# Image 0 in fewer, wider pieces; absolute sums and tops of two weight blocks moved ahead; late stores issued by ScalarE

## The chip, the cores and the metric

The kernel runs on all 8 NeuronCores of one Trainium2 chip, four images on each core. Nothing is exchanged between cores. The metric is the device time of the slowest core in microseconds; lower is better. Engine names in the profile: PE is TensorE, DVE is VectorE, ACT is ScalarE, POOL is GpSimd, SP is SyncE, which only issues transfers.

## The reference

The input x has 32 images of 512 channels and 56 x 56 pixels. The layer normalises x in 32 groups of 16 channels, makes attention vectors from the pooled result, and applies a 1 x 1 convolution whose weights are mixed for each image:

```python
g = group_norm(x)                                   # 32 groups, per image
h = relu(batch_norm(mean(g, pixels) @ fc_w.T))      # 32 hidden units
ch, fl = sigmoid(h @ ch_w.T + ch_b), sigmoid(h @ fl_w.T + fl_b)
kn = softmax(h @ kn_w.T + kn_b)                     # 4 kernels
agg = einsum('bk,koc->boc', kn, weight)             # 512 x 512 per image
y = einsum('bchw,boc->bohw', g * ch, agg) * fl
out = x + batch_norm(y)
```

## The kernel before, in words

**Tiling.** Channels lie in four tiles of 128 partitions. An image has 3136 pixels, cut into 7 chunks of 448; a core has 28 chunks, f = 0 to 27. The ring `x_ring` holds 14 chunks (two images); a chunk is loaded into it, its result is added in place, it is stored from there, and its slot is then loaded with chunk f + 14.

**Products.** For each chunk and each of four output blocks TensorE accumulates 12 matmuls of 128 x 128 by 448: high and low float16 halves of weights and pixels (high x high, high x low, low x high), over seven banks of PSUM. ScalarE normalises the pixels (`norm`), makes the high halves (`split` on ScalarE) and drains the banks (`evacuate`); VectorE makes the low halves (`split` on VectorE) and the statistics of chunks to come (`stats`); POOL adds the drained result to the ring (`add`). Chunks 5 and 6 are drained by VectorE instead, with the add in the same instruction (`merge`).

**Order.** Every engine runs an order written out by hand, with semaphores between them. For each coming image b + 1, the loop over chunks has fixed places: statistics of the last chunks, `channel_means`, `group_mean`, `group_var` on VectorE, ln and exp on ScalarE (`guess`), `pool_means` on VectorE, `hidden` on TensorE inside chunk n = 3 of the present image, logits, exponentials, mixing of the weights, their high and low halves. From image 1 on `guess` stands at tile 0 of chunk n = 3, that is in chunks 10 and 17.

**Start.** SyncE issues 17 pieces of image 0 (`PIECES`: tile, first chunk, end chunk), the first 72 KB of the parameters behind the second piece, the other 326 KB behind the last, then eight pieces of the weights (512 KB each, two for each block of outputs), then chunk 7 and later ones. VectorE takes the statistics piece by piece. ScalarE then does `guess(0)` and the sums of absolute weights (`absolute_sum`; parts 0, 1 are the halves of block 0, parts 2, 3 those of block 1), from which TensorE and VectorE find a scale for each block: `block_row` turns the sums, VectorE's `block_top` takes the maximum, TensorE's `block_top` spreads it, `block_unit` and `block_scale` make the scale. VectorE mixes block 0 in two halves (front, rear), TensorE mixes block 1 by diagonal matrices (`kdiag`, L742 and L1079). Before the mixing TensorE runs matmuls on ones whose result nobody reads (`keep_awake`, L969).

**Queues.** SyncE issues all loads and stores, in the order of its loop (L317 to L326): wait for the results of chunk f, store f, wait until a store has landed, load f + 14. Up to f = 4 (`LATE`) it waits for the store before the last, from then on for the one just issued:

```python
for done in [f - 1] * (1 <= f <= LATE) + [f] * (f >= LATE):
    if done + RING < TOTAL:
        sp.wait_ge(chunk_out[done % RING], 16)
        load(done + RING)
```

## Time and profile before

| | |
|---|---|
| median of 3 runs | 304.77 us (302.05 to 305.69) |
| profiled execution | 306.27 us |
| span of its slowest core (core 3) | 304.5 us |
| spans of the cores | 298.9 to 304.5 us |
| PE busy | 270.5 us (89%), 1422 matmuls |
| ACT busy | 222.9 us (73%) |
| DVE busy | 215.2 us (71%) |
| POOL busy | 153.0 us (50%) |
| moved | 56.24 MB, mean 185 GB/s |

Spans are counted from the first to the last instruction of a core; the time of an execution also has what lies around them. In the profile a row names the line of the kernel, the engine, the operation and the tile written and read. A note in brackets behind a row is the idle time of that engine just before, and what ended it.

### The profile page before, as it was taken

How to read it: one execution, taken by the hardware profiler on the slowest of the kernel's cores; microseconds unless marked ns; L12 is line 12 of the kernel's file. 1: busy time of each engine (PE TensorE's matmuls, PEld its weight loads, DVE VectorE, ACT ScalarE, POOL GpSimd, SP SyncE). 2: the span in 40 equal slices, each digit the busy share in tenths (PEclk: the TensorE clock that was granted, in tenths of full speed). 3: DMA queues.
4: the chain of work that ended last, by engine and by line, in shares of the span. 5: the costliest groups of instructions: out<-in, count | busy, mean ns of one | idle time of the engine just before them, and what ended most of it. 6: DMA issues, size and time to landing. Idle time of an engine off the chain costs nothing.

```text
span 304.5 us, 4004 instructions; the slowest of 8 cores (298.9 to 304.5 us)
## 1 busy us (share of the span) xinstructions
PE 270.5 (89%) x1422; PEld 140.6 (46%) x1422; DVE 215.2 (71%) x348; ACT 222.9 (73%) x311; POOL 153.0 (50%) x116
## 2 busy tenths in 40 slices
PE   0004999999999999995999999999999999999996
PEld 0003544555555555552455555555555555555554
DVE  2788798999889999758799869647798332222202
ACT  1002998999699978774695999778995998777740
POOL 0200000599472045564269687656399776565450
PEclk9999999999999999999899999999999999999999
DMA  7999927998946854766675677411312333333314
GB/s 173 314 322 331 327 105 178 300 342 249 371 134 163 237 156 171 214 180 175 202 226 214 210 253 229 156 64 58 123 40 80 123 121 121 123 122 121 123 68 174
DMA packets 29972, 56.24 MB, mean 185 GB/s; under 512 B 1280, under 2 KB 27392, under 8 KB 29952
## 3 DMA queue, kind: packets, MB, share of 16 engines
q1 hardware_dynamic: 29952, 55.99, 57.8%
q8 instruction: 11, 0.18, 0.2%
q14 instruction: 9, 0.07, 0.1%
HBM read 30.29 MB, written 25.69 MB: 184 GB/s over the span
## 4 chain that ended last, share of the span: by engine, by line
PE 80%; DMA 10%; DVE 4%; SPq 2%; issue 1%; ACT 1%; POOL 0%; DVEq 0%; ACTq 0%
PE product L1033 12%; PE product L1038 11%; PE product L1017 11%; PE product L1042 11%; PE product L1019 11%; PE product L1018 11%; DMA x_ring<-x 7%; DMA out<-x_ring 3%; SPq L303 2%; PE product L1058 2%; PE product L1063 2%; PE product L1053 2%; PE product L969 1%; PE product L1009 1%; PE product L1007 1%
## 5 line engine op out<-in xcount | busy, mean ns | idle before, releaser
L952 POOL TENSOR_TENSOR x_ring<-x_ring,y 128x448 f32<-128x448 f32 x100 | 149.8, 1517 | 117.9 <-ACT y L366 117.2
L366 ACT ACTIVATE y<-product,out_bias,out_scale 128x448 f32<-128x448 f32 x100 | 71.4, 719 | 28.3 <-PE product L1019 19.3
L715 DVE TENSOR_TENSOR x_lo<-x_norm,x_hi 128x1792 f16<-128x1792 f32 x27 | 61.3, 2271 | 43.4 <-ACT x_hi L357 43.4
L347 ACT ACTIVATE x_norm<-x_ring,norm_bias,norm_scale 128x448 f32<-128x448 f32 x108 | 80.5, 751 | 0.0
L1018 PE MATMUL product<-x_lo,w_hi 128*128 128x448 f16 x200 | 70.9, 355 | 0.0
L1019 PE MATMUL product<-x_hi,w_lo 128*128 128x448 f16 x200 | 70.9, 355 | 0.0
L1017 PE MATMUL product<-x_hi,w_hi 128*128 128x448 f16 x200 | 70.9, 355 | 0.0
L517 DVE BATCH_NORM_STATS2 chunk_stats<-x_ring 128x6 f32<-128x448 f32 x84 | 45.5, 609 | 5.0 <-DMA x_ring<-x 5.0
L357 ACT ACTIVATE x_hi<-x_norm 128x1792 f16<-128x1792 f32 x26 | 44.1, 1696 | 0.8
L1033 PE MATMUL product<-x_hi,w_hi 128*128 128x448 f16 x200 | 42.3, 355 | 0.0
L1042 PE MATMUL product<-x_lo,w_hi 128*128 128x448 f16 x200 | 41.9, 352 | 0.0
L1038 PE MATMUL product<-x_hi,w_lo 128*128 128x448 f16 x200 | 41.9, 352 | 0.0
L969 PE MATMUL product<-ones 128*128 128x256 f16 x30 | 5.5, 359 | 26.9 <-DVE mean_var L537 26.9
L1033 PEld LDWEIGHTS product<-x_hi,w_hi 128*128 128x128 f16 x200 | 19.8, 99 | 18.8 <-issue 0.9
L1017 PEld LDWEIGHTS product<-x_hi,w_hi 128*128 128x128 f16 x200 | 20.0, 100 | 18.2 <-issue 0.2
L1019 PEld LDWEIGHTS product<-x_hi,w_lo 128*128 128x128 f16 x200 | 19.7, 98 | 18.5 <-issue 0.4
L1018 PEld LDWEIGHTS product<-x_lo,w_hi 128*128 128x128 f16 x200 | 19.7, 98 | 18.1 <-issue 0.2
L1038 PEld LDWEIGHTS product<-x_hi,w_lo 128*128 128x128 f16 x200 | 19.6, 98 | 18.3
L1042 PEld LDWEIGHTS product<-x_lo,w_hi 128*128 128x128 f16 x200 | 19.6, 98 | 18.3
L691 DVE SCALAR_TENSOR_TENSOR mixed_weight<-weight,exp_logits,mixed_weight 128x2048 f32<-128x2048 f32 x9 | 25.1, 2792 | 1.2 <-ACT mixed_weight L426 1.0
L526 DVE BATCH_NORM_STATS2 chunk_stats<-x_ring 128x6 f32<-128x448 f32 x28 | 15.9, 614 | 8.4 <-DMA x_ring<-x 8.4
L372 ACT ACTIVATE ln_var<-var_eps 128x4 f32<-128x4 f32 x4 | 0.8, 202 | 25.7 <-DVE var_eps L578 25.7
(119 smaller groups left out, 200.1 us busy)
## 6 DMA issues: line engine op xcount, KB each, us to landing
out<-x_ring SPq DMA_DIRECT2D x27, 896.0 KB, 4.6
x_ring<-x SPq DMA_DIRECT2D x21, 896.0 KB, 7.3
x_ring<-x SPq DMA_DIRECT2D x11, 448.0 KB, 10.5
weight<-wt SPq DMA_DIRECT2D x8, 512.0 KB, 16.0
x_ring<-x SPq DMA_DIRECT2D x6, 224.0 KB, 12.4
out<-x_ring SPq DMA_DIRECT2D x3, 224.0 KB, 2.0
params<-par SPq DMA_DIRECT2D x1, 326.0 KB, 14.0
out<-x_ring SPq DMA_DIRECT2D x2, 112.0 KB, 1.7
```

The source lines that it names most:

```text
L347: ins = nc.scalar.activation(xn[:, f % 2, t], ring(f)[:, t], ACT.Identity, bias=nbias[:, b % 2, t:t + 1], scale=nscale[:, b % 2, t:t + 1])
L357: nc.scalar.activation(xhi[:, f % 2], xn[:, f % 2], ACT.Copy).then_inc(hi_ready, 1)
L366: nc.scalar.activation(y[:, place(f) % 2, t], acc[k % BANKS][:, 0:COLS], ACT.Identity, bias=obias[:, t:t + 1], scale=oscale[:, f // CHUNKS ...
L517: ins = nc.vector.bn_stats(bst[:, f // CHUNKS % 2, t, f % CHUNKS], ring(f)[:, t])
L715: nc.vector.tensor_tensor(lo_of(f), norm_of(f), hi_of(f), ALU.subtract).then_inc(lo_ready, 1)
L952: nc.gpsimd.tensor_tensor(ring(f)[:, t], ring(f)[:, t], y[:, place(f) % 2, t], ALU.add).then_inc(add_done, 1)
L1017: nc.tensor.matmul(bank(f, o), whi[:, b % 2, o, t], hi, start=(t == 0), stop=False)
L1018: nc.tensor.matmul(bank(f, o), whi[:, b % 2, o, t], lo, start=False, stop=False)
L1019: ins = nc.tensor.matmul(bank(f, o), wlo[:, b % 2, o, t], hi, start=False, stop=(t == CT - 1))
L1033: nc.tensor.matmul(bank(f, o), whi[:, b % 2, o, t], hi_of(f)[:, t], start=(t == 0), stop=False)
L1038: nc.tensor.matmul(bank(f, o), wlo[:, b % 2, o, t], hi_of(f)[:, t], start=False, stop=False)
L1042: ins = nc.tensor.matmul(bank(f, o), whi[:, b % 2, o, t], lo_of(f)[:, t], start=False, stop=(t == CT - 1))
```

## The change

1. Image 0 comes in 11 pieces instead of 17, up to four chunks wide, and the parameters in one transfer of 398 KB, behind tile 2 and ahead of tile 3. POOL's chain on the parameters waits for it.
2. ScalarE does the absolute sums of block 0 ahead of `guess(0)`, and those of block 1 right behind it; the exponentials follow, those of the kernels first.
3. VectorE computes the logits of kernels and channels in two steps, takes the tops of blocks 0 and 1 right behind them, and makes `kdiag` ahead of the sigmoids. TensorE turns the sums and spreads the tops of both blocks ahead of the mixing of block 1; 16 and 8 matmuls on ones instead of 18 and 12.
4. Stores of chunks 4 to 26 are issued by ScalarE, at tile 0 of the next chunk, behind its drain and its `norm`. SyncE keeps stores 0 to 3 and the tail, and loads f + 14 as soon as store f has landed.

```diff
--- before.py
+++ after.py
@@ -63,7 +63,6 @@
     HALF = CT // 2
     front, rear, whole = slice(0, HALF), slice(HALF, CT), slice(0, CT)
     where, n_par = columns(CT)
-    early_par = where["bn_m"][1]
 
     x_d = x.rearrange("b (t p) n -> b p t n", p=P)
     out_d = out.rearrange("b (t p) n -> b p t n", p=P)
@@ -208,7 +207,7 @@
         MERGED = [CHUNKS - 2, CHUNKS - 1]
         PLAIN = [f for f in range(LAST) if f not in MERGED]
 
-        LATE = 4
+        EARLY_STORES = 4
 
         def place(f):
 
@@ -221,8 +220,7 @@
         ABS_OF = [[j for j, (block, _) in enumerate(ABS_PARTS) if block == o] for o in range(CT)]
 
 
-        piece_in = [sem(f"piece_in_{j}") for j in range(5 * CT)]
-        early_params_in = sem("early_params_in")
+        piece_in = [sem(f"piece_in_{j}") for j in range(3 * CT)]
         params_in = sem("params_in")
         weight_in = [sem(f"weight_in_{j}") for j in range(2 * CT)]
         chunk_in = [sem(f"chunk_in_{k}") for k in range(RING)]
@@ -290,8 +288,8 @@
         NORM_AHEAD, SPLIT_AHEAD = 2, 1
 
 
-        PIECES = [(0, 0, 1), (0, 1, 3), (0, 3, 5), (0, 5, 7), (1, 0, 2), (1, 2, 4), (1, 4, 6), (1, 6, 7),
-                  (2, 0, 1), (2, 1, 3), (2, 3, 5), (2, 5, 7), (3, 0, 2), (3, 2, 4), (3, 4, 5), (3, 5, 6), (3, 6, 7)]
+        PIECES = [(0, 0, 1), (0, 1, 3), (0, 3, 7), (1, 0, 4), (1, 4, 7), (2, 0, 4), (2, 4, 7),
+                  (3, 0, 3), (3, 3, 5), (3, 5, 6), (3, 6, 7)]
 
         @block.sync
         def _(sp):
@@ -301,9 +299,8 @@
             for j, (t, n, end) in enumerate(PIECES):
                 cols = slice(n * COLS, end * COLS)
                 sp.dma_start(xs[:, 0, t, cols], x_d[0, :, t, cols]).then_inc(piece_in[j], 16)
-                if j == 1:
-                    sp.dma_start(pa[:, 0:early_par], par[:, 0:early_par]).then_inc(early_params_in, 16)
-            sp.dma_start(pa[:, early_par:], par[:, early_par:]).then_inc(params_in, 16)
+                if (t, end) == (2, CHUNKS):
+                    sp.dma_start(pa[:, :], par[:, :]).then_inc(params_in, 16)
             for j in range(2 * CT):
                 sp.dma_start(w[:, j // 2, j % 2], wt[:, j // 2, j % 2]).then_inc(weight_in[j], 16)
             load(CHUNKS)
@@ -314,16 +311,15 @@
                 sp.wait_ge(mm_done, products)
                 load(f)
 
-            for f in range(LAST):
-                if f in MERGED:
-                    sp.wait_ge(merge_done, CT * (MERGED.index(f) + 1))
-                else:
-                    sp.wait_ge(add_done, CT * (place(f) + 1))
-                sp.dma_start(out_d[f // CHUNKS, :, :, pixels(f)], ring(f)).then_inc(chunk_out[f % RING], 16)
-                for done in [f - 1] * (1 <= f <= LATE) + [f] * (f >= LATE):
-                    if done + RING < TOTAL:
-                        sp.wait_ge(chunk_out[done % RING], 16)
-                        load(done + RING)
+            for f in range(EARLY_STORES):
+                sp.wait_ge(add_done, CT * (f + 1))
+                sp.dma_start(out_d[0, :, :, pixels(f)], ring(f)).then_inc(chunk_out[f], 16)
+                if f:
+                    sp.wait_ge(chunk_out[f - 1], 16)
+                    load(f - 1 + RING)
+            for f in range(EARLY_STORES - 1, TOTAL - RING):
+                sp.wait_ge(chunk_out[f], 16)
+                load(f + RING)
             for j, (t, first, end) in enumerate(TAIL):
 
                 sp.wait_ge(tail_done[j], 1)
@@ -366,6 +362,14 @@
                 nc.scalar.activation(y[:, place(f) % 2, t], acc[k % BANKS][:, 0:COLS], ACT.Identity, bias=obias[:, t:t + 1],
                                      scale=oscale[:, f // CHUNKS % 2, t:t + 1]).then_inc(evac_done, 1)
 
+            def store(f):
+
+                if f in MERGED:
+                    act.wait_ge(merge_done, CT * (MERGED.index(f) + 1))
+                else:
+                    act.wait_ge(add_done, CT * (place(f) + 1))
+                act.dma_start(out_d[f // CHUNKS, :, :, pixels(f)], ring(f)).then_inc(chunk_out[f % RING], 16)
+
             def guess(b):
 
                 act.wait_ge(var_ready, b + 1)
@@ -441,13 +445,13 @@
             nc.scalar.activation(ln_all[:, :], v_all[:, :], ACT.Ln).then_inc(bn_guess_ready, 1)
             act.wait_ge(bn_guess_ready, 1)
             nc.scalar.activation(r_all[:, :], ln_all[:, :], ACT.Exp, scale=-0.5).then_inc(bn_guess_ready, 1)
-            guess(0)
             absolute_sum(0)
             absolute_sum(1)
+            guess(0)
             absolute_sum(2)
-            channel_exponentials(1, CH)
+            absolute_sum(3)
             kernel_exponentials(0)
-            absolute_sum(3)
+            channel_exponentials(2, CH)
             first_hi(0, 0)
             first_hi(0, 1)
             first_whi(0, front)
@@ -464,7 +468,7 @@
             for t in range(CT):
                 norm(1, t)
             first_whi(3, whole)
-            channel_exponentials(2, FL)
+            channel_exponentials(3, FL)
             for t in range(CT):
                 norm(2, t)
             split(2)
@@ -488,11 +492,13 @@
                                              bias=obias[:, t:t + 1]).then_inc(tail_biased, 1)
                     if f >= 1 and f + NORM_AHEAD < TOTAL:
                         norm(f + NORM_AHEAD, t)
+                    if f > EARLY_STORES and t == 0:
+                        store(f - 1)
                     if b + 1 < B:
                         if (n, t) == at["guess"]:
                             guess(b + 1)
                         if (n, t) == at["exp"]:
-                            channel_exponentials(b + 3, slice(KERNELS, HEADS))
+                            channel_exponentials(b + 4, slice(KERNELS, HEADS))
                             kernel_exponentials(b + 1)
                         if (n, t) == at["mix"]:
                             first_mix(b + 1)
@@ -725,34 +731,32 @@
             pool_means(0)
             dve.wait_ge(bn_ready, 1)
             hidden_units(0)
-            logits(slice(KN.start, CH.stop))
+            logits(KN)
             kernel_max(0, 1)
-
-
-
+            logits(CH)
             block_top(0)
-            sigmoid_sums(CH, 1)
-            after()
-            sigmoids(CH)
+            block_top(1)
             dve.wait_ge(ksum_ready, 1)
-            dve.wait_ge(weight_in[0], 16)
-            after()
-            norm_scale(0)
             dve.wait_ge(params_in, 16)
             nc.vector.tensor_tensor(kdiag[:, :, :], p_("ident").unsqueeze(1).to_broadcast([P, KERNELS, P]),
                                     ez[:, KN].unsqueeze(2).to_broadcast([P, KERNELS, P]),
                                     ALU.mult).then_inc(kdiag_ready, 1)
+            sigmoid_sums(CH, 1)
+            dve.wait_ge(weight_in[0], 16)
             step(first_mix(0, 0, front))
             after(1)
-            norm_bias(0)
-            after()
-            step(first_mix(0, 1, front))
+            sigmoids(CH)
             block_unit(0)
             after(1)
+            norm_scale(0)
+            step(first_mix(0, 1, front))
+            after(1)
+            norm_bias(0)
+            block_scale(0)
+            after()
             step(first_mix(0, 2, front))
+            block_unit(1)
             after(1)
-            block_scale(0)
-            after()
             first_mix(0, 3, front).then_inc(first_mix_ready, 1)
 
             def block_weights_in(o):
@@ -767,16 +771,14 @@
 
             dve.wait_ge(weight_in[1], 16)
             step(first_mix(0, 0, rear))
-            block_top(1)
+            after(1)
+            block_scale(1)
             after()
             step(first_mix(0, 1, rear))
             after()
             step(first_mix(0, 2, rear))
-            block_unit(1)
-            after(1)
+            after()
             first_mix(0, 3, rear).then_inc(first_mix_ready, 1)
-            after()
-            block_scale(1)
 
             block_weights_in(2)
             step(first_mix(2, 0, whole))
@@ -893,7 +895,7 @@
                         if (n, t) == at["logits"]:
                             hidden_units(b + 1)
                             logits(slice(0, HEADS))
-                            kernel_max(b + 1, b + 3)
+                            kernel_max(b + 1, b + 4)
                         if (n, t) in at["mix"]:
                             mix_kernel(b + 1, 1 + at["mix"].index((n, t)))
                         if (n, t) == at["split"]:
@@ -920,7 +922,7 @@
                 pool.wait_ge(bn_order, done[0])
 
 
-            pool.wait_ge(early_params_in, 16)
+            pool.wait_ge(params_in, 16)
             nc.gpsimd.tensor_scalar(v_all[:, :], pa[:, where["bn_v"][0]:where["abn_v"][1]], BN_EPS, None,
                                     ALU.add).then_inc(bn_vars_ready, 1)
             pool.wait_ge(bn_guess_ready, 2)
@@ -941,7 +943,6 @@
             step(nc.gpsimd.tensor_tensor(hbias[:, :], p_("abn_b"), hbias[:, :], ALU.subtract))
             after()
             nc.gpsimd.tensor_tensor(obias[:, :], p_("bn_b"), obias[:, :], ALU.subtract).then_inc(bn_ready, 1)
-            pool.wait_ge(params_in, 16)
             nc.gpsimd.tensor_tensor(fca[:, :, :], p_("fc").rearrange("p (t a) -> p t a", t=CT),
                                     arow[:, :].unsqueeze(1).to_broadcast([P, CT, HIDDEN]),
                                     ALU.mult).then_inc(fca_ready, 1)
@@ -1066,11 +1067,13 @@
             pe.wait_ge(const_ready, 1)
             pe.wait_ge(params_in, 16)
             pe.wait_ge(means_ready, 1)
-            keep_awake(18)
+            keep_awake(16)
             hidden(0)
             block_row(0)
-            keep_awake(12)
+            block_row(1)
+            keep_awake(8)
             block_top(0)
+            block_top(1)
 
             pe.wait_ge(kdiag_ready, 1)
             pe.wait_ge(weight_in[2], 16)
@@ -1078,10 +1081,6 @@
             for k in range(KERNELS):
                 ins = nc.tensor.matmul(mix_p[:, :].rearrange("p (h c) -> p h c", h=2), kdiag[:, k], w[:, 1, :, k],
                                        start=(k == 0), stop=(k == KERNELS - 1))
-                if k == 0:
-                    block_row(1)
-                if k == 2:
-                    block_top(1)
             ins.then_inc(block_mixed, 1)
             high(0, 0)
             weight_low(0, 0)
```

## Rows read from the trace of the kernel before

**Rows 1.** The page: busy tenths of TensorE in 40 equal slices of core 3's span.
```profile
PE   0004999999999999995999999999999999999996
```
**Rows 2.** Cores: span and mean granted TensorE clock.
```profile
core 3: 304.5 us, clock 0.994
...
core 7: 300.7 us, clock 1.000
```
**Rows 3.** Waits of PE, core 3: us in total, times, longest us.
```profile
PE product L969 <- DVE mean_var L537: 26.9, 1, 26.9
PE small L964 <- DVE fc_sums L603: 3.5, 1, 3.5
```
**Rows 4.** Waits of PE, core 7.
```profile
PE small L964 <- DVE fc_sums L603: 0.8, 1, 0.8
```
**Rows 5.** Timeline of core 3, start: start us, us, engine, line, operation, tiles.
```profile
23.45 2.89 DVE L526 BATCH_NORM_STATS2 chunk_stats<-x_ring 128x6 f32<-128x448 f32 x5 [0.27 <-DMA x_ring<-x]
...
26.46 0.45 POOL L945 TENSOR_TENSOR fc_scaled<-params,abn_scale 128x128 f32<-128x128 f32 x1 [15.58 <-DMA params<-par]
...
28.58 0.20 ACT L372 ACTIVATE ln_var<-var_eps 128x4 f32<-128x4 f32 x1 [20.60 <-DVE var_eps L578]
...
30.16 1.06 ACT L394 ACTIVATE y<-weight 128x1024 bf16<-128x1024 f32 x1
...
31.13 0.19 ACT L394 ACTIVATION_READ_ACCUMULATOR y<-weight 128x1 f32 x1
31.34 0.19 DVE L608 TENSOR_TENSOR hidden<-small,hidden_bias 128x32 f32<-128x32 f32 x1 [0.80 <-PE small L964]
...
33.34 0.69 DVE L742 TENSOR_TENSOR y<-params,exp_logits 128x512 f32<-128x512 f32 x1
...
34.33 0.48 DVE L675 SCALAR_TENSOR_TENSOR mixed_weight<-weight,exp_logits,mixed_weight 128x256 f32<-128x256 f32 x1
...
34.40 1.41 ACT L402 ACTIVATE w_hi<-x_ring,norm_bias,norm_scale 128x448 f16<-128x448 f32 x2
...
38.64 0.51 ACT L420 ACTIVATE w_hi<-mixed_weight,weight_scale 128x256 f16<-128x256 f32 x1 [0.89 <-DVE weight_scale L669]
...
39.99 0.93 PE L1058 MATMUL product<-w_hi,w_lo 128*128 128x448 f16 x4 [0.16 <-DVE w_lo L682]
```
**Rows 6.** Windows of core 3: busy us by engine, PEclk, DMA share, GB/s.
```profile
5.00:10.00 5.00, 0.00 (x0) 0.00 (x0) 2.31 (x4) 0.47 (x2) 1.83 (x8) 1.00 0.91 261
15.00:20.00 5.00, 0.00 (x0) 0.00 (x0) 4.33 (x9) 0.00 (x0) 0.00 (x0) 1.00 1.00 332
```
**Rows 7.** Timeline of PE, core 3, start.
```profile
26.86 4.00 PE L969 MATMUL product<-ones 128*128 128x256 f16 x18 [26.86 <-DVE mean_var L537]
...
31.89 1.49 PE L969 MATMUL product<-ones 128*128 128x256 f16 x12
...
35.67 1.98 PE L1079 MATMUL product<-weight,y 128*128 128x512 f32 x4
```
**Rows 8.** Timeline of SyncE's issues, core 3 (L306 params, L299 loads, L322 stores).
```profile
12.35 1.22 SPq L306 DMA_DIRECT2D params<-par  x1
...
93.49 7.28 SPq L299 DMA_DIRECT2D x_ring<-x  x2
...
120.68 0.37 SPq L299 DMA_DIRECT2D x_ring<-x  x1
121.09 0.51 SPq L322 DMA_DIRECT2D out<-x_ring  x1
131.00 0.37 SPq L299 DMA_DIRECT2D x_ring<-x  x1
```
**Rows 9.** Timeline of DVE, core 3: the first statistics of image 3.
```profile
137.31 2.21 DVE L517 BATCH_NORM_STATS2 chunk_stats<-x_ring 128x6 f32<-128x448 f32 x4 [3.37 <-DMA x_ring<-x]
```
**Rows 10.** Timeline of core 3 in chunk 17: pooled vector of image 3.
```profile
206.93 0.22 DVE L588 TENSOR_TENSOR newton<-rstd_guess 128x4 f32<-128x4 f32 x1 [5.19 <-ACT rstd_guess L374]
...
209.35 0.30 PEld L964 LDWEIGHTS small<-fc_sums,ones 128*128 128x128 f32 x2 [0.48 <-DVE fc_sums L603]
```

More of the change, by code:

```diff
@@ L744, in _ @@
                                     ALU.mult).then_inc(kdiag_ready, 1)
+            sigmoid_sums(CH, 1)
+            dve.wait_ge(weight_in[0], 16)
             step(first_mix(0, 0, front))
             after(1)
-            norm_bias(0)
-            after()
-            step(first_mix(0, 1, front))
+            sigmoids(CH)
             block_unit(0)
             after(1)
-            step(first_mix(0, 2, front))
+            norm_scale(0)
+            step(first_mix(0, 1, front))
             after(1)
+            norm_bias(0)
             block_scale(0)
             after()
+            step(first_mix(0, 2, front))
+            block_unit(1)
+            after(1)
             first_mix(0, 3, front).then_inc(first_mix_ready, 1)
```

## The prediction

> **What bounds the kernel now.** I read the busy shares over time first. TensorE is idle for four slices and then full to the end, but for one slice near 140 us [rows 1]. So the time is when the products start, plus the stalls among them, plus a tail. The table of cores gives the slowest core 304.5 us at a mean clock of 0.994 and core 7 300.7 us at 1.000 [rows 2]. TensorE's waits say which stalls there are: it waits 26.9 us for the statistics of image 0, and later once 3.5 us for the pooled vector of image 2 [rows 3]; on core 7 that wait is 0.8 us [rows 4]. A clock of 0.994 over 304.5 us is 1.8 us lost, and it fell right behind the long stall. Without stall and loss core 3 would need 304.5 - 3.5 - 1.8 = 299.2 us and core 7 300.7 - 0.8 = 299.9 us. I take 299.9 as the slowest core without stalls, and work from there. Around the span lie 306.27 - 304.5 = 1.8 us. The profiled execution is 1.5 us above the median of 304.77; since cores differ by their stall, I take the median to be an execution with less of it.
>
> **The start.** The timeline of core 3 [rows 5] gives the chain: last statistics of image 0, ln and exp of the variance (28.58), pooled vector, hidden units on VectorE (31.34), first normalised pixels (34.40), rear half of block 0's weights (38.64), and at 39.99 the first product with low weights, from which on TensorE is full.
>
> - Transfers. Eleven pieces replace seventeen, and 398 KB of parameters in one transfer now lie ahead of tile 3, where 72 KB lay there before and 326 KB behind the last piece. In steady state the engines move 332 GB/s, from 5 to 10 us only 261 at a share of 0.91 [rows 6]. So the last piece lands 334,000 B / 332 GB/s = 1.0 us later; wider pieces also leave VectorE three statistics behind when they land, 0.5 us at 0.58 each (five in 2.89) less what was behind before. What the wide pieces give back of the ramp is not shown: at least nothing; at most twice the deficit of that window, 2 x 5 x (1 - 261/332) = 2.1 us, for 0 to 10 us. I take 0.7, near the idle share (0.09 x 5 = 0.45, and a little for the first window), since issuing was well ahead of the moving.
> - The two absolute sums ahead of ln and exp. This is the largest term. All bytes ahead of weight piece 0 are the same as before, so it lands as before: the parameters had landed by 26.46, and 524 KB take 1.6 us each, so piece 1 is in between 29.6 and 30.1 (the second sum ran at 30.16). I take 29.9. That sum then takes 1.06 + 0.19, so ScalarE gets to ln at 31.1 where it was there at 28.58: +2.5 us. The statistics' own delay, 1.0 + 0.5, gives 30.1 and is hidden under this; were the weights a microsecond earlier, it would be next.
> - From the hidden units on. Logits in two steps, two tops, and the kernel maximum cost about what the one wider step, one top and the sigmoids cost: the diagonal matrices stay 2.0 us behind the hidden units. They take 0.69 (33.34). Before, the bias followed one mix; now a mix, three small ones and a second mix of 0.48 lie between, some 0.9 us more, so that the first normalised pixels come 4.0 us behind the hidden units, 3.1 before (31.34 to 34.40). But the pace was set by the rear half, 7.3 us behind (38.64), where VectorE had waited for the second top among TensorE's mixing. With tops 0 and 1 done beforehand it goes: 4.0, two tiles 1.4, front half 0.5, two tiles 1.4 on ScalarE is 7.2. So 0.1 us of 2.5 comes back: +2.4. On TensorE the rows and tops leave the mixing of block 1 (0.5 us each matmul, 1.98 for four [rows 7]); it ends 6.9 us behind the hidden units, ahead of the 7.7 at which the rear half is ready, and costs nothing.
> - POOL's chain waits for the parameters, which now land behind tile 2: 1.6 MB of tile 3 at 332 GB/s are 4.8 us, so near 22. Its fourteen small instructions, at 0.45 at most [rows 5], and two of ScalarE, idle then, end before 29, ahead of the pooled vector at 32. Free.
>
> Start: +2.4 - 0.7 = +1.7 us.
>
> **The stores.** Before, SyncE's queue held all: store f, wait until it landed, load f + 14, store f + 1. So the loads come at 93.49 (two, 17 behind store 4), 120.68, 131.00, and each store stands right behind a load [rows 8]. Load 21, issued at 131.00, is what VectorE waits for until 137.31, 3.4 us [rows 9], and that becomes the 3.5 us of TensorE. After: load 17 needs only store 3 and leaves before store 4, store 4 and load 18 have the engines to themselves, and ScalarE issues store 7 at its place in chunk 8, about 119.3, in place of 121.09 and ahead of load 20. If store 7 lands 9 us later, load 21 is issued at 128 and lands near 134.5, where VectorE would need it at 133.9. The base of 299.9 is without stall and without loss of clock; I put 0.2 us of stall back on the slowest core.
>
> What ScalarE pays: 23 issues. The price on this engine is not shown; SyncE's issues take 0.37 to 0.51 us, 1.22 where the queue was full [rows 8]. I take 0.45, as these queues are short. In most chunks ScalarE waits over 1 us for TensorE, and the issue is free. It is not free where it stands ahead of ln and exp for the next image, in chunks 10 and 17: at 206.93 VectorE has waited 5.2 us for that exp, and the weights load behind it waits for the pooled vector by 0.48 us [rows 10]. There is no slack, so each issue goes through: 2 x 0.45 = +0.9 us. Store 5 also waits on ScalarE for VectorE's merge, and the high weights of image 1 are queued behind it; I count nothing, since VectorE is itself late for their low halves.
>
> **The sum.** 299.9 + 1.7 + 0.2 + 0.9 = 302.7, and 1.8 around it: 304.5 us, against 306.27 profiled and 304.77 in the median. The change gives up at the start and before the exps nearly what it gains at the stall.
>
> **Rivals.**
> - The ramp closes: wide pieces give 2.1 us instead of 0.7, and the first weights are in with the variance. Start +0.3, time 303.1, down to 302.4 if core 3's 299.2 is the base, and to 301.5 if the issues ahead of the exps are free too. For it: the ramp at 261 GB/s. Against: the share is 0.91 there, so engines were mostly busy. Chance 0.18.
> - Slower: TensorE's clock. Sixteen warming matmuls end at about 31.5, the hidden units come only at 33.2, and eight follow in place of twelve. Eighteen took 4.00 us, 0.22 each, the 1.2 GHz level; the twelve later 1.49, 0.12 each, the 2.4 GHz level, with hardly a gap between [rows 7]. If the clock is at its lower level when the mixing of block 1 starts, its eight matmuls take up to 4 us more, of which about 2 before it rises again; 0.8 of them are hidden under the rear half. The limit is the 0.8 us. The products start 1.2 to 3 us later: 305.7 to 307.5, slower than before. The Trainium skill, TensorE: Matmul & The Clock Gate (What's actually happening), says that the half-rate state is the default and activity lifts it, which the eighteen slow matmuls agree with. Chance 0.16.
> - The stores bring nothing: loads and stores wait for bytes, not for a queue. Each store took 9 to 10 us from issue to the next load [rows 8]. Then core 3 keeps its stall and clock loss: 304.5 + 1.7 + 0.45 + 1.8 = 308.4 us. The Trainium skill (Trainium Kernel Development and Optimization, Key Constraints) speaks for this: transfers of all queues run on the same 16 engines, and issuing from several engines saves only issue time. By that rule the separate queue is worth nothing; but here the order of issue changes too, and other cores show 0.8 us [rows 4] with the same queue. Chance 0.12.
> - Something not listed, to either side: 0.06.
>
> **The numbers.** The forecast has 0.48, with its own range 303.0 to 305.8 (ramp 2.1 to 0, issue 0.37 to 1.2). The range 301.5 to 307.5 takes in the first two rivals and leaves out the third and most of the last. A measurement of this kernel tells about 2% from no change, 6.1 us: below 298.7 or above 310.9. Faster asks for all stalls gone and a start 3 us earlier, 0.04; slower for the third rival and more, 0.05; the rest, 0.91, lies within.
>
> **What would show it.** Ln of image 0 on ScalarE near 30.4 behind two absolute sums, the second waiting for its weights; hidden units near 33.1; first low-weight product near 41.7; in chunks 10 and 17 TensorE waits 0.4 to 0.6 us each for the pooled vector on every core; load 21 issued near 129 and no long wait of VectorE for it; clock 1.00 on all cores. The prediction falls if weight piece 1 lands before 29, if the mixing of block 1 takes over 5 us, or if the wait for load 21 stays at 3 us.

## The result, and the profile after

The changed kernel is a little slower: the ratio of its time to that of the kernel before, on one chip, is 1.0042 with a 95% interval of 1.0022 to 1.0061. The medians of 22 executions each are 305.33 us after and 303.44 us before; some executions, three of the 22 after among them, and all executions in ten of the eighteen later runs, fell where the clock of a die or of the whole chip was lowered for most of the kernel, and no ratio uses them. The ratio makes +1.3 us of the 303.44; the two medians lie 1.9 us apart. The forecast was 304.5 us, 0.3 below the 304.77 known then; the kernel before has a median 1.3 us lower than that in these 22 executions. So the time came out near and the direction did not.

The table of cores of the changed kernel (span, mean granted clock of TensorE), to be read against [rows 2]:

```profile
core 0: 303.4 us, clock 1.000
core 1: 300.6 us, clock 1.000
core 2: 300.0 us, clock 1.000
core 3: 302.8 us, clock 0.989
...
core 6: 301.7 us, clock 1.000
core 7: 302.6 us, clock 0.989
```

Before, two cores were long, core 3 [rows 2] and core 1, and the rest lay between 298.9 and 301.0:

```profile
core 1: 303.3 us, clock 0.994
...
core 4: 301.0 us, clock 0.999
```

Now five cores (0, 3, 4, 5, 7) lie between 302.6 and 303.4. TensorE's waits on core 0, the slowest, have changed as well (us in total, times, longest):

```profile
PE product L970 <- DVE mean_var L543: 27.5, 1, 27.5
PE small L965 <- DVE fc_sums L609: 1.2, 1, 1.2
```

The wait of 3.5 us in chunk 10 [rows 3] is gone, on every core. The 1.2 us are another wait of the same line: it is the one at the start, between the warming matmuls and the hidden units of image 0. Here is that stretch of core 0 (start us, us, engine, line, operation), which answers to [rows 5, 7]:

```profile
27.48 3.57 PE L970 MATMUL product<-ones 128*128 128x256 f16 x16 [27.48 <-DVE mean_var L543]
...
29.20 1.06 ACT L398 ACTIVATE y<-weight 128x1024 bf16<-128x1024 f32 x1 [0.63 <-DMA weight<-wt]
...
30.26 0.19 ACT L376 ACTIVATE ln_var<-var_eps 128x4 f32<-128x4 f32 x1
...
32.26 0.64 PE L965 MATMUL small<-fc_sums,ones 128*128 128x32 f32 x2 [1.20 <-DVE fc_sums L609]
...
33.00 0.19 DVE L614 TENSOR_TENSOR hidden<-small,hidden_bias 128x32 f32<-128x32 f32 x1 [0.80 <-PE small L965]
...
34.62 1.89 PE L970 MATMUL product<-ones 128*128 128x256 f16 x8
...
37.37 6.08 PE L1082 MATMUL product<-weight,y 128*128 128x512 f32 x8
...
43.55 0.69 ACT L424 ACTIVATE w_hi<-product,weight_scale 128x512 f16<-128x512 f32 x1 [2.25 <-PE product L1082]
...
44.05 0.92 PE L1059 MATMUL product<-w_hi,w_lo 128*128 128x448 f16 x4
```

And TensorE's own timeline of core 1 in the same stretch, one of the two cores (1 and 2) without any of the loss:

```profile
32.70 0.41 PE L965 MATMUL small<-fc_sums,ones 128*128 128x32 f32 x2 [0.45 <-DVE fc_sums L609]
...
34.73 1.05 PE L970 MATMUL product<-ones 128*128 128x256 f16 x8
...
36.24 3.70 PE L1082 MATMUL product<-weight,y 128*128 128x512 f32 x8
...
41.24 0.93 PE L1059 MATMUL product<-w_hi,w_lo 128*128 128x448 f16 x4 [0.16 <-DVE w_lo L688]
```

Up to the hidden units the two are the same (33.00 and, on core 1, 33.22). Then the eight warming matmuls take 1.89 us on core 0 and 1.05 on core 1, and the mixing of block 1 6.08 against 3.70. That is TensorE at 1.2 GHz for all or most of it. The windows of core 3 have it in the granted clock (busy us of PE, PEld, DVE, ACT, POOL; PEclk; DMA share; GB/s):

```profile
30.00:35.00 5.00, 3.49 (x21) 2.09 (x20) 3.06 (x15) 3.89 (x11) 0.00 (x0) 0.94 0.99 328
35.00:40.00 5.00, 5.00 (x15) 2.83 (x13) 4.18 (x18) 2.43 (x5) 0.00 (x0) 0.50 0.93 329
40.00:45.00 5.00, 5.00 (x19) 2.23 (x18) 3.46 (x7) 3.12 (x7) 0.00 (x0) 0.88 0.08 31
```

PEclk 0.50 is the level of 1.2 GHz. TensorE's own rows of core 3 show where it fell:

```profile
32.60 0.41 PE L965 MATMUL small<-fc_sums,ones 128*128 128x32 f32 x2 [1.18 <-DVE fc_sums L609]
...
34.40 1.89 PE L970 MATMUL product<-ones 128*128 128x256 f16 x8
```

The durations tell two cases apart. On all eight cores the sixteen warming matmuls take 3.3 to 3.6 us, 0.21 to 0.22 each: the lower level, for all or nearly all of them. On cores 3, 4, 5 and 7 the two matmuls of the hidden units then take 0.41 us, as on core 1, and the eight warming matmuls behind them 1.80 to 1.89. There the clock had come up, and it fell again behind a wait of 1.2 to 2.2 us and small products with gaps. On core 0 the two take 0.64 us, and the pace stays low well into the mixing: there the clock had not come up at all. Core 6 began like core 0 (0.64), but its clock was up when it mixed (3.70). The clock column shows only the first case. It reads 1.000 for core 0, as it reads 1.00 during the sixteen slow matmuls on every core; there the durations decide.

**A sum that holds everywhere.** Behind the first product with low weights nothing but stalls separates the cores. Core 0: 303.4 - 44.05 = 259.35; core 1: 300.6 - 41.24 = 259.36; core 3: 302.8 - 43.46 = 259.34. So a core's span is the time of that product, plus 259.4, plus its later stalls with the clock lost in them. The kernel before has the same: core 3 with 304.5 - 39.99 = 264.5 [rows 2, 5] carries 5.1 us of stall and clock. All experiments below are read with this sum.

### The profile page after: what moved, and what is told of

It is laid out like the page before. It is cut to its first block, busy times and chain, and to the rows that moved or that the text cites. A ratio compares the mean times of both kernels' runs of the same rounds, so it can differ in the third digit from the quotient of the medians.

```text
span 303.4 us, 3987 instructions; the slowest of 8 cores (300.0 to 303.4 us)
## 1 busy us (share of the span) xinstructions
PE 271.8 (90%) x1416; PEld 141.5 (47%) x1416; DVE 215.1 (71%) x350; ACT 222.6 (73%) x311; POOL 155.3 (51%) x116
## 4 chain that ended last, share of the span: by engine, by line
PE 87%; DMA 6%; SPq 3%; DVE 1%; ACT 1%; issue 1%; ACTq 0%; DVEq 0%
PE product L1039 12%; PE product L1034 12%; PE product L1043 12%; PE product L1018 12%; PE product L1019 12%; PE product L1020 12%; DMA weight<-wt 6%; PE product L1064 2%; PE product L1054 2%; PE product L1059 2%; PE product L1082 2%; SPq L301 2%; PE product L1010 1%; PE product L1009 1%; PE product L1008 1%; PE product L970 1%
## 5 line engine op out<-in xcount | busy, mean ns | idle before, releaser
L953 POOL TENSOR_TENSOR x_ring<-x_ring,y 128x448 f32<-128x448 f32 x100 | 152.2, 1539 | 115.9 <-ACT y L362 115.3
L721 DVE TENSOR_TENSOR x_lo<-x_norm,x_hi 128x1792 f16<-128x1792 f32 x27 | 60.0, 2221 | 43.4 <-ACT x_hi L353 43.4
L353 ACT ACTIVATE x_hi<-x_norm 128x1792 f16<-128x1792 f32 x26 | 44.1, 1696 | 0.8
L970 PEld LDWEIGHTS product<-ones 128*128 128x128 f16 x24 | 3.3, 144 | 29.1 <-issue 27.9
```

The costliest lines, as they stand in the source:

```text
L353: nc.scalar.activation(xhi[:, f % 2], xn[:, f % 2], ACT.Copy).then_inc(hi_ready, 1)
L721: nc.vector.tensor_tensor(lo_of(f), norm_of(f), hi_of(f), ALU.subtract).then_inc(lo_ready, 1)
L953: nc.gpsimd.tensor_tensor(ring(f)[:, t], ring(f)[:, t], y[:, place(f) % 2, t], ALU.add).then_inc(add_done, 1)
```

## The experiments

Each kernel was timed beside the kernel before on its own chip; ratios are to that. In the names, b_ is made from the kernel before and a_ from the changed one. The theory after the result: the stores pay as forecast, the start costs the forecast 1.7 us, and a lower clock on most cores costs 1.5 to 3 us more. The rivals: the stores bring nothing, or something in the new order itself is wrong.

**The stores alone.** b_act_stores is the kernel before, with only this part of the change (the core of it: SyncE issues stores 0 to 3 and from there loads alone, ScalarE the other stores):

```diff
-            for f in range(LAST):
+            for f in range(EARLY_STORES):
...
+            for f in range(EARLY_STORES - 1, TOTAL - RING):
+                sp.wait_ge(chunk_out[f], 16)
+                load(f + RING)
...
+                    if f > EARLY_STORES and t == 0:
+                        store(f - 1)
```

> The kernel before with the fourth part of the change alone: stores of chunks 4 to 26 issued by ScalarE, SyncE loads as soon as a store has landed. If the stall of TensorE in chunk 10 came from the loads standing behind stores in one queue, no core waits there for the pooled vector, the slowest core is near 300 us, and the time is 1.5 to 2 us below before (ratio 0.994). If the stores bring nothing, as all queues share the same engines, it stays at 1.000. An issue ahead of ln and exp that costs ScalarE its 0.38 us would add 0.7 to 0.9 us to either.

Measured: 303.12 us, ratio 0.9903 (0.9880 to 0.9927); repeated on another chip (b_act_stores_2, below) 302.10 us, 0.9934 (0.9906 to 0.9962). So two measurements of one kernel lie 0.3% apart on two chips, with intervals that overlap, which limits every comparison below that joins two chips. In the profiled execution the spans of all eight cores lie between 299.6 and 300.2, so the spread of [rows 2] is gone. Core 3's ScalarE in chunk 8:

```profile
118.35 0.72 ACT L365 ACTIVATE y<-product,out_bias,out_scale 128x448 f32<-128x448 f32 x1 [0.68 <-PE product L1051]
118.45 0.38 ACTq L374 DMA_DIRECT2D out<-x_ring  x1
118.98 0.75 ACT L346 ACTIVATE x_norm<-x_ring,norm_bias,norm_scale 128x448 f32<-128x448 f32 x1
```

Store 7 leaves at 118.45, 2.6 us earlier than the 121.09 of [rows 8], and its 0.38 us of issuing lie wholly inside the activation that began at 118.35. Load 21 follows on SyncE:

```profile
123.68 0.37 SPq L299 DMA_DIRECT2D x_ring<-x  x1
```

It left at 131.00 before [rows 8]. Of these 7.3 us, 2.6 are store 7 leaving earlier. The other 4.7 are its landing: 5.2 us from issue to the next load (118.45 to 123.68) against 9.9 before (121.09 to 131.00), where it stood 0.4 us behind load 20. VectorE needs its pixels at 131.40, and has them:

```profile
131.18 0.19 DVE L564 TENSOR_REDUCE group_sums<-turned_mean_var 128x2 f32<-128x32 f32 x1
131.40 2.21 DVE L526 BATCH_NORM_STATS2 chunk_stats<-x_ring 128x6 f32<-128x448 f32 x4
```

The wait of 3.37 us [rows 9] has gone. This rival of the prediction ("the stores bring nothing") falls. The Trainium skill (Trainium Kernel Development and Optimization, Key Constraints) says that transfers issued from several engines run on the same 16 DMA engines and that this saves only issue time. The bytes and the DMA engines are indeed the same here, but the measurement shows more than issue time: an issue is 0.38 us, load 21 left 7.3 us earlier, and the kernel gained 0.7 to 1.0%.

**The same order in one queue.** Is it the order alone? b_one_queue_3 keeps one queue and puts load f + 14 behind store f + 1 for every f:

```diff
-                    for done in [f - 1] * (1 <= f <= LATE) + [f] * (f >= LATE):
+                    for done in [f - 1] * (f >= 1):
```

> The kernel before, one queue, load f + 14 behind store f + 1 for every f. Theory order of issue: the stall in chunk 10 falls under 0.8 us on every core, ratio 0.990 to 0.994, as with ScalarE's stores. Theory second queue: ratio 0.998 to 1.000.

Measured: 305.22 us, 1.0050 (1.0027 to 1.0074): slower than before, with a wait for the pooled vector of 1.2 to 2.6 us on every core. My theory that the order of issue was enough falls; the ratio lies above the other theory's 0.998 to 1.000 as well. Core 5, SyncE's issues:

```profile
116.72 0.37 SPq L322 DMA_DIRECT2D out<-x_ring  x1
118.35 0.38 SPq L299 DMA_DIRECT2D x_ring<-x  x1
125.80 0.37 SPq L322 DMA_DIRECT2D out<-x_ring  x1
126.22 0.50 SPq L299 DMA_DIRECT2D x_ring<-x  x1
```

and its VectorE:

```profile
136.47 2.21 DVE L517 BATCH_NORM_STATS2 chunk_stats<-x_ring 128x6 f32<-128x448 f32 x4 [3.04 <-DMA x_ring<-x]
```

Load 21 now leaves at 126.22, 4.8 us earlier than before, but 0.4 us behind store 8, and VectorE can start on it only at 136.47, 10.2 us later; before, it left 0.4 us ahead of a store and took 6.3 (131.00 to 137.31). This is no matter of one core: from the issue of load 21 to VectorE's start on it, all eight cores here need 8.0 to 10.2 us, and the seven cores that waited for it before needed 6.0 to 6.7. With ScalarE's queue it leaves 3.9 us ahead of store 8 (123.68 against 127.53) and is in well before 131.40. In both one-queue kernels a load and a store leave here as a pair, 0.4 us apart; with two queues, each leaves when its own condition is met.

**The change without its stores.** a_sp_stores is the changed kernel with all stores and loads back in SyncE's queue, as before the change.

> The changed kernel with its fourth part undone: all stores and loads in SyncE's queue again, the new start kept. The new start alone should cost 2.5 to 4 us at the first low-weight product, and the stall in chunk 10 comes back on some cores: 306 to 308 us, ratio 1.010 to 1.014. If the stores bring nothing it equals the changed kernel, 305.3.

Measured: 308.95 us, 1.0087 (1.0053 to 1.0121). On the slowest core, 5, TensorE's waits are:

```profile
PE small L956 <- DVE fc_sums L600: 3.7, 2, 2.7
```

One of the two is the start's (0.9), the other, 2.7 us, is the stall in chunk 10. The sum: first low-weight product at 43.66, + 259.4, + 2.7, leaves 1.6 us of the span of 307.4 for the clock lost behind the stall, as on core 3 before (264.5 - 259.4 - 3.5 = 1.6). The new start makes the kernel slower by 0.9%, and by the ratios, from two chips, the stores take back about half of it. Alone they brought 0.7 to 1.0%. In the trace two cores have the stall here, five before; whether a later start hides part of the stall stays open.

**More warming matmuls.** In the changed kernel only the number of matmuls on ones is raised, first 16 to 22, and then both groups:

```diff
-            keep_awake(16)
+            keep_awake(28)
...
-            keep_awake(8)
+            keep_awake(12)
```

> The changed kernel with 22 matmuls on ones ahead of the hidden units instead of 16, nothing else. Theory clock: TensorE's pause between those matmuls and the hidden units goes, its clock is at 2.4 GHz when block 1 is mixed, the eight matmuls take 3.7 us instead of up to 6.1 on every core, the first low-weight product comes near 41.5 instead of 44 and the time is about 302.5, ratio 0.997. Theory order: what costs is that ln and exp stand behind the sums; mixing may be faster, but the rear half is no earlier and the time stays above 304.5.

> The changed kernel with 28 and 12 matmuls on ones. In an earlier trace all eight cores mixed block 1 in 3.7 us, first low-weight product at 40.9 to 41.8. Theory clock: 1.4 us over the kernel with ScalarE's stores alone, ratio 0.994 to 0.995, and about 2.5 us under the changed kernel. Theory order: 0.9965 or more.

Measured: with 22, 305.11 us against 305.91 before, 0.9965 (0.9938 to 0.9993); seven cores mix in 3.70 us, and core 4, where the mixing took 5.37 and the first low-weight product came at 44.78, is the slowest at 304.1. With 28 and 12, 303.27 us, 0.9990 (0.9961 to 1.0020); all eight cores mix in 3.70, and their spans are 300.5 to 301.7. TensorE of the slowest, core 3:

```profile
28.34 5.71 PE L970 MATMUL product<-ones 128*128 128x256 f16 x28 [28.34 <-DVE mean_var L543]
33.88 0.31 PE L965 MATMUL small<-fc_sums,ones 128*128 128x32 f32 x2
34.12 1.03 PE L978 MATMUL product<-params,weight_abs_sums 128*1 128x128 f32 x8
35.08 1.48 PE L970 MATMUL product<-ones 128*128 128x256 f16 x12
...
37.03 3.70 PE L1082 MATMUL product<-weight,y 128*128 128x512 f32 x8
...
42.31 0.93 PE L1059 MATMUL product<-w_hi,w_lo 128*128 128x448 f16 x4 [0.16 <-DVE w_lo L688]
```

No wait for the pooled vector is left; the warming runs up to 33.9. That is too long: ln began at 30.53 on this core, and the matmuls of the hidden units come 3.35 us behind it, where they come 2.0 us behind in the changed kernel (30.26 to 32.26 on core 0). So the filler itself delays the start by 1.35 us here, and a number between 22 and 28 may be better; none was tried.

Twelve extra matmuls and four, which compute nothing, take 1.0042 to 0.999: the interval of the one ends at 1.0020, that of the other begins at 1.0022, on different chips. With the traces, in which each core's span follows its first low-weight product, this shows that the lower clock in the mixing costs the time, and that more warming keeps it away. It does not show that the pause alone lowers the clock, since more matmuls lengthen the work and shorten the pause together. The pause alone does not sort the cores: with 22, cores 0 and 1 waited 0.9 and 1.2 us and mixed in 3.70, core 4 waited 1.0 and mixed in 5.37.

I also ran the changed kernel and the copy with 28 and 12 side by side:

> The changed kernel as it is, beside its copy with 28 and 12 warming matmuls on one chip, to price the lower clock at the start directly. Theory clock: five or so of eight cores mix block 1 in 5.3 to 6.1 us at the 1.2 GHz level against 3.70, their first low-weight product comes at 43.3 to 44.1 against 41.2 to 42.3, and with the rear half at 8.0 us behind the hidden units the slowest core loses 1.2 to 2 us: this kernel 1.004 to 1.006 of the kernel before, 0.004 to 0.006 above the copy. Theory cover: the time lost at the start is given back later by stalls that a later start hides; then the two are within 0.002 of each other.

> The changed kernel with 28 and 12 warming matmuls in place of 16 and 8. Theory clock: all eight cores mix block 1 in 3.70 us, first low-weight product at 41 to 42.3 us, time 0.998 to 1.001 of the kernel before, 1.2 to 2 us below the changed kernel of the same chip. Theory cover: within 0.6 us of it.

Of these two only the starts are read. They repeat the pattern: four of eight cores mixed in 5.6 to 5.9 us in the one, none over 3.70 in the other. The price of the lower clock on one and the same chip stays unmeasured.

**The pieces alone, with the stores.** b_act_pieces_3 is b_act_stores with the eleven pieces and the one parameter transfer, in the old order of the start; b_act_stores_2 ran beside it, and both beside a_awake28_12_3.

> The kernel before with stores of chunks 4 to 26 by ScalarE: ratio 0.990 as measured, no core over 300.5 us; here beside the one-queue kernel on the same chip.

> The same with the 11 pieces and one parameter transfer. In two earlier traces of this kernel the first low-weight product came at 40.6 to 41.5 us, 0.9 later than before, with the clock up. So 0.9 us over the kernel with ScalarE's stores alone: ratio 0.993.

Measured: 302.10 and 302.70 us (the latter 0.9966, 0.9941 to 0.9991). The first low-weight product comes at 39.5 to 40.6 in the one and 40.3 to 41.4 in the other: the wide pieces and the parameters ahead of tile 3 cost 0.8 us at the start, and 0.6 us of time.

**Old pieces with the new order.** a_old_pieces is the changed kernel with the seventeen pieces and two parameter transfers of before.

> The changed kernel with the 17 pieces and the two parameter transfers of before. Theory clock and order: statistics come 1 us earlier, but ln still waits for the second absolute sum and so for the weights; the first low-weight product does not move, and TensorE's pause behind its 16 matmuls grows by 1 us, so that the low clock shows on more cores: ratio 1.004 to 1.008. Theory pieces: the parameters ahead of tile 3 are what costs at the start; 1 us faster than the changed kernel, ratio 1.001.

It was run twice, and only the start is read, here of a_old_pieces_2. The last statistics end earlier (25.4 to 26.5 against 26.6 to 28.2), but ln is no earlier (30.1 to 31.9): it waits for the second absolute sum, and that for its weights. TensorE's pause grows to 2.5 to 3.8 us, half of the cores mix at the lower clock, and the first low-weight product comes at 42.0 to 44.7. In the new order the time of the weights rules, not that of the statistics, as the prediction had it.

**Ln and exp first again.** a_guess_first undoes one move in the changed kernel:

```diff
-            absolute_sum(0)
-            absolute_sum(1)
             guess(0)
+            absolute_sum(0)
+            absolute_sum(1)
```

> The changed kernel with ln and exp of image 0 put back ahead of the absolute sums of block 0, nothing else. Ln then comes near 29.1 instead of 30.3 to 30.9. Theory order: hidden units and everything behind them 1.2 to 1.5 us earlier, time 304. Theory clock: the hidden units come right behind the 16 matmuls, the clock stays up, and the gain is 3 to 4 us, time 302 or less.

Measured: 307.05 us, 1.0048 (1.0023 to 1.0074); neither theory was right. Ln does come earlier, at 29.65 on core 0 against 30.26, and the hidden units at 32.18 against 33.00. But then (core 0):

```profile
34.91 1.01 PE L978 MATMUL product<-params,weight_abs_sums 128*1 128x128 f32 x4 [1.88 <-ACT y L398]
...
35.95 0.28 DVE L668 TENSOR_REDUCE weight_top<-product 1x1 f32<-1x128 f32 x1 [2.02 <-PE product L978]
36.16 0.67 DVE L741 TENSOR_TENSOR y<-params,exp_logits 128x512 f32<-128x512 f32 x1
```

The sum of block 1 is late, TensorE waits 1.88 us for it, and VectorE, whose new order has the top of block 1 ahead of the diagonal matrices (L741), waits 2.02 and makes them at 36.16 in place of 34.93. The mixing starts at 38.4 to 39.5, at the lower clock on five cores. On the same five cores (here core 2) the matmuls of the hidden units already take 0.63 to 0.64 us, although the pause ahead of them is only 0.16:

```profile
27.73 3.57 PE L970 MATMUL product<-ones 128*128 128x256 f16 x16 [27.73 <-DVE mean_var L543]
31.47 0.63 PE L965 MATMUL small<-fc_sums,ones 128*128 128x32 f32 x2 [0.16 <-DVE fc_sums L609]
...
38.41 6.34 PE L1082 MATMUL product<-weight,y 128*128 128x512 f32 x8
```

So sixteen warming matmuls can leave the clock at its lower level without any long pause behind them; the old eighteen, 4.00 us, were followed by matmuls at the upper level [rows 7]. The new orders of ScalarE and VectorE belong together: with half of the move the first low-weight product comes at 43.4 to 45.9, in the changed kernel at 40.7 to 44.1. The ratios, 1.0048 and 1.0042 from two chips, do not tell the two apart.

Only the starts are read, too, of earlier tries of kernels told above: b_one_queue, b_act_pieces and a_awake28_12, once under these names and once with _2. With what was expected of them and of the second a_old_pieces:

> The kernel before, all stores and loads still in SyncE's queue, but load f + 14 now stands behind store f + 1 for every f, not only for the first: SyncE waits for the store before the last. Theory order of issue: what helped was that no store stands behind the wait for the one before; the stall in chunk 10 goes or falls under 0.8 us on every core, ratio 0.990 to 0.994. Theory second queue: the gain needs ScalarE's own queue; the ratio stays at 0.998 to 1.000.

> The kernel before with stores by ScalarE and with the 11 pieces and the one parameter transfer, but the old order of sums, logits, tops and warming matmuls. It is to be held against the same without the new pieces (ratio 0.990). Statistics end 0.8 to 1.5 us later and ln waits for them: 0.993 to 0.995. If wide pieces give back the ramp, the same 0.990.

> The changed kernel with 28 and 12 matmuls on ones instead of 16 and 8. With 22 and 8 seven cores of eight mixed block 1 in 3.7 us and one in 5.4, and that one was the slowest core. Theory clock: with 28 and 12 all eight mix in 3.7 us, no core is slower than 302.5, the ratio is 0.992 to 0.995. Theory order: matmuls on ones delay the hidden units by up to 0.5 us, nothing else changes, ratio as with 22 and 8 or worse, 0.997 or more.

> The changed kernel with the 17 pieces and two parameter transfers of before. Theory clock and order: ln still waits for the second absolute sum, the first low-weight product does not come earlier, and TensorE's pause behind its 16 matmuls grows by 1 us: ratio 1.004 to 1.008, the changed kernel's or above. Theory pieces: the parameters ahead of tile 3 are what costs; 1 us faster than the changed kernel, ratio 1.001.

> The kernel before, all stores and loads still in SyncE's queue, but load f + 14 stands behind store f + 1 for every f. Theory order of issue: the stall in chunk 10 goes or falls under 0.8 us on every core, ratio 0.990 to 0.994. Theory second queue: the gain needs ScalarE's own queue; the ratio stays at 0.998 to 1.000.

> The kernel before with stores by ScalarE and with the 11 pieces and the one parameter transfer, old order otherwise. Against 0.990 without the new pieces: statistics end 0.8 to 1.5 us later and ln waits for them, 0.993 to 0.995. If wide pieces give back the ramp, 0.990.

> The changed kernel with 28 and 12 matmuls on ones instead of 16 and 8. Theory clock: all eight cores mix block 1 in 3.7 us, no core is slower than 302.5 us, ratio 0.992 to 0.995. Theory order: ratio as with 22 and 8 (0.9965) or worse.

What their starts show agrees with the above: with the old order and the new pieces the first low-weight product came at 40.4 to 41.5, and with 28 and 12 warming matmuls all eight cores mixed in 3.7 us.

**The sum over one chip.** Before 303.45; stores by ScalarE 302.10 (-1.35); and the pieces 302.70 (+0.6); and the new order, with the clock held up by more warming, 303.27 (+0.6, the delay by the long filler included). The rest, to 1.0042 of 303.45 = 304.7 (+1.5, or 0.8 to 2.0 over the interval of the ratio), is the clock; this last step joins two chips. The version that beats both kernels is the kernel before with nothing but the stores moved: 0.990 and 0.993.

## Why the prediction missed its direction

- **Transfers.** Forecast: last piece 1.0 us later, ramp back 0.7. In the first 10 us the eight cores moved 213 GB/s in the mean, 202 before, so 0.11 MB more, 0.3 us at 332 GB/s: half of the term. From core to core the difference runs from -0.03 to 0.2 MB. The rival of the ramp that closes entirely falls: from 5 to 10 us the cores move 256 to 301 GB/s, 232 to 292 before.
- **Ln and exp behind two sums.** Forecast: ln at 30.4. Measured: 30.26 on core 0, and 30.12 to 30.92 over the cores; the second sum waited for its weights until 29.20. Right.
- **From the hidden units on.** Forecast: hidden units at 33.1, first low-weight product at 41.7, 8.6 us behind. Where the clock was up, 33.22 and 41.24 (core 1): 8.0 behind, so the forecast was 0.6 us too dear. That a_awake28_12_3 comes to 41.2 to 42.3, near the forecast, is in part the long filler's delay.
- **The mixing of block 1.** This step failed: "it ends 6.9 us behind the hidden units, ahead of the 7.7 at which the rear half is ready, and costs nothing". With the clock up it ended 6.7 behind (36.24 + 3.70 - 33.22). On five cores it ended 9.2 to 10.5 behind (37.37 + 6.08 - 33.00 on core 0), and the first low-weight product came at 43.3 to 44.1, 1.6 to 2.4 us behind the forecast 41.7. The mechanism stood among the rivals, with this place, this price (1.2 to 3 us) and the bound at which it shows (mixing over 5 us), at a chance of 0.16. But the working had already made the pause: sixteen matmuls that end at 31.5 and hidden units at 33.2. And its own rows had eighteen matmuls at the lower level to their end [rows 7], and the change took two of them away. The slowest of eight cores sets the time, so it only had to happen on one. The forecast should have taken it. The Trainium skill, TensorE: Matmul & The Clock Gate (What's actually happening), has the half rate as the default state and activity as what lifts it. The trace agrees: 0.22 us for each of the sixteen first matmuls of core 0, and 0.50 in the granted clock of core 3 behind a wait of 1.2 us.
- **The stores.** Forecast: stall of chunk 10 gone, load 21 near 129. Measured: gone on every core, load 21 at 126.35 on core 0 of the changed kernel. Right in mechanism, and the 0.2 us of stall put back did not come: b_act_stores has spans of 299.6 to 300.2 where the base of my sum was 299.9.
- **ScalarE's issues.** Forecast: 2 x 0.45 = +0.9 us. Measured: nothing. Each issue takes 0.38 us, as forecast, but ScalarE's queue starts it while the activation ahead is still running. Of the 23 issues, 18 lie wholly inside an activation; the others start with none running or end just behind one. In chunk 10 of the changed kernel, core 0:

```profile
140.10 0.73 ACT L362 ACTIVATE y<-product,out_bias,out_scale 128x448 f32<-128x448 f32 x1 [0.68 <-PE product L1043]
140.19 0.38 ACTq L371 DMA_DIRECT2D out<-x_ring  x1
140.72 0.75 ACT L343 ACTIVATE x_norm<-x_ring,norm_bias,norm_scale 128x448 f32<-128x448 f32 x1
141.37 0.19 ACT L376 ACTIVATE ln_var<-var_eps 128x4 f32<-128x4 f32 x1
```

  The weights load behind the exp waits 0.49 us there and 0.48 in chunk 17, as in [rows 10], and TensorE not at all. The term was argued from an issue that stands in line with the activations; it runs beside them.
- **The numbers.** A base of 299.9 is a first product at 40.5 by the sum of 259.4; + 1.7 makes it 42.2 (the 41.7 above is core 3's 39.99 + 1.7), and the slowest core had it at 44.05, 1.85 later. So the span is 299.9 + 1.7 + 1.85 = 303.45, measured 303.4, against 302.7 in the forecast: one term of 1.85 left out, and 1.1 us put in that did not come (0.9 of issues, 0.2 of stall), which hid it in the size. The 1.85 is itself a difference, the clock's 2.45 less the 0.6 by which the rest of the start was too dear. So the near time is luck. With the term, and without the 1.1, the profiled time would have been 303.45 + 1.8 = 305.25, above even the 304.77 I held for the median before; it was 305.20. The direction also hung on that 304.77, from three executions; 22 have 303.44, and against this the same forecast of 304.5 would have been a slowdown. The forecast should have been set against a range of that width. Its own range was summed too narrow as well: a ramp of 2.1 to 0 and issues of 0.37 to 1.2 make 302.9 to 306.7 of 304.5, not 303.0 to 305.8.

## What to carry to other kernels

When a change lengthens a dependent chain at the start, ask of each engine on another path whether its filler still covers the new length; filler sized to the old chain leaves TensorE short of work, and what follows can run at the lower clock, here 6.08 us in place of 3.70; filler that is too long delays the chain in its turn. Price such a thing for the slowest core and not for the usual one. And a single queue that waits for completions couples loads to stores: moving one of the two kinds to an engine whose queue runs beside its work was worth 0.7 to 1.0% here, as it let a load leave 7.3 us earlier.

## What the hardware showed that I had not expected

- An issue on ScalarE's queue cost the engine nothing: 23 issues of 0.38 to 0.43 us, 18 of them wholly inside an activation, and spans at the base of the sum.
- In the changed kernel, pauses of 1.2 to 2.2 us at TensorE, on five of eight cores, were followed by a mixing at the lower clock; pauses of 0.4 and 0.6 us on cores 1 and 2 were not, and on core 6, with 1.5, the clock was up before the mixing. With a pause of only 0.16 us behind the same sixteen matmuls (a_guess_first) the clock was at its lower level on five cores. So neither the pause nor the work ahead of it sorts the cores alone, and one program on one chip falls to either side.
- A load issued 0.4 us behind a store of the same size in one queue took 8.0 to 10.2 us, one issued 0.4 us ahead of it 6.0 to 6.7.
- The granted clock of a core can read 1.000 while its matmuls take 6.08 us in place of 3.70. It did so on cores whose clock had not come up before.
